# An RNN and an LSTM in one kernel: TensorE's program in a loop, and a copy moved behind h in VectorE's order

**Profile.** How to read it: one execution, slowest core, us unless ns; L and a number is a source line. 1 busy time by engine, 2 the same in 40 slices (tenths; PEclk the granted TensorE clock), 3 DMA queues, 4 the chain that set the end, 5 groups by cost and what they waited for, 6 DMA issues and landing times.

```text
span 630.9 us, 48609 instructions
## 1 busy us (share of the span) xinstructions
PE 488.7 (77%) x21286; PEld 416.2 (66%) x21286; DVE 448.3 (71%) x3111; ACT 366.2 (58%) x1795; POOL 69.1 (11%) x324
## 2 busy tenths in 40 slices
PE   7678877888778778777877877777777777777776
PEld 4667666767667667666766766666666666666664
DVE  5667767777767767776777777677667767666676
ACT  2556656656556556555656666556556556555563
POOL 1111111111011111111111111011010111111100
PEclk9999999999999999999999999999999999999999
DMA  8000000000000000000000000000000000000000
GB/s 278 30 7 9 10 7 8 10 8 9 8 7 10 8 7 10 8 7 9 10 7 9 9 7 9 10 7 9 9 8 9 9 7 10 7 9 9 7 9 7
DMA packets 11012, 9.94 MB, mean 16 GB/s; under 512 B 9632, under 2 KB 10416, under 8 KB 10416
## 3 DMA queue, kind: packets, MB, share of 16 engines
q1 hardware_dynamic: 10504, 6.83, 3.8%
q10 hardware_dynamic: 296, 0.01, 0.0%
HBM read 4.73 MB, written 2.10 MB: 11 GB/s over the span
## 4 chain that ended last, share of the span: by engine, by line
PE 45%; DVE 40%; issue 13%; DMA 1%; SPq 0%; ACT 0%
PE lstm_acc L426 40%; DVE gates L340 8%; DVE bank L325 7%; DVE o_z L330 6%; DVE terms L335 6%; DVE bank L340 6%; PE rnn_acc L426 5%; DVE lstm_z L325 5%; DVE lstm_h L351 3%; DMA lstm_wh<-lstm_wh_dram 1%; SPq L153 0%; DVE lstm_wh L315 0%; SPq L154 0%; SPq L155 0%; DVE rnn_z L310 0%
## 5 line engine op out<-in xcount | busy, mean ns | idle before, releaser
L426 PE MATMUL lstm_acc<-lstm_wh,lstm_h 128*8 128x96 f32 (+2 forms) x12288 | 299.6, 238 | 104.4 <-DVE lstm_h L351 80.2
L426 PEld LDWEIGHTS lstm_acc<-lstm_wh,lstm_h 128*8 128x8 f32 (+1 forms) x12288 | 243.1, 99 | 155.6 <-DVE lstm_h L351 117.5
L240 ACT ACTIVATE rnn_h<-rnn_z,rnn_b 128x8 f32<-128x8 f32 x512 | 126.0, 293 | 112.8 <-DVE rnn_z L310 112.8
L426 PE MATMUL rnn_acc<-rnn_wh,rnn_h 128*8 128x96 f32 (+3 forms) x4096 | 152.7, 247 | 15.3 <-issue 14.6
L325 DVE STREAM_TRANSPOSE bank<-lstm_acc 128x96 f32<-128x96 f32 x256 | 76.4, 298 | 98.7 <-PE lstm_acc L426 98.7
L426 PEld LDWEIGHTS rnn_acc<-rnn_wh,rnn_h 128*8 128x8 f32 (+3 forms) x4096 | 101.6, 100 | 24.6 <-issue 21.1
L184 POOL TENSOR_TENSOR x_in<-x_in,rnn_h 128x16 f32<-128x16 f32 x249 | 54.9, 220 | 530.1 <-ACT rnn_h L240 530.1
L426 PE MATMUL lstm_acc<-lstm_wx,x_in 128*32 128x96 f32 (+1 forms) x3072 | 93.3, 238 | 11.0 <-issue 10.9
L247 ACT ACTIVATE gates<-bank 128x24 f32<-128x24 f32 x256 | 48.7, 190 | 72.7 <-DVE bank L325 71.6
L426 PEld LDWEIGHTS lstm_acc<-lstm_wx,x_in 128*32 128x32 f32 x3072 | 77.7, 110 | 15.9 <-issue 15.2
L335 DVE SCALAR_TENSOR_TENSOR terms<-gates 128x16 f32<-128x16 f32 x512 | 86.0, 168 | 0.0
(11 more groups left out here) (35 smaller groups left out, 186.5 us busy)
## 6 DMA issues: line engine op xcount, KB each, us to landing
y_dram<-y_down SPq DMA_DIRECT2D x64, 32.0 KB, 1.5
x_down<-x_dram SPq DMA_DIRECT2D x1, 1888.0 KB, 10.2
lstm_wx<-lstm_wx_dram SPq DMA_DIRECT2D x1, 1024.0 KB, 7.5
lstm_wh<-lstm_wh_dram SPq DMA_DIRECT2D x1, 1024.0 KB, 9.2
rnn_wx<-rnn_wx_dram SPq DMA_DIRECT2D x1, 256.0 KB, 3.4
rnn_wh<-rnn_wh_dram SPq DMA_DIRECT2D x1, 256.0 KB, 3.2
x_down<-x_dram SPq DMA_DIRECT2D x1, 96.0 KB, 7.1
x_down<-x_dram SPq DMA_DIRECT2D x1, 64.0 KB, 2.1
```

What stands on the lines that cost most here:

```text
L240: nc.scalar.activation(rnn_h[:, (s + 1) % STEPS, k, cols(p + 1)], z[:, k, cols(p)], TANH, bias=rnn_b[:, k:k + 1]).then_inc(rnn_h_ready[k], 1)
L426: last = nc.tensor.matmul(acc[LANES * j:LANES * j + m, 0:moving.shape[-1]], stationary, moving, start=start, stop=True, skip_group_check=True,
```

**Old kernel.**

| | before |
|---|---|
| median of three runs, us | 632.67 (628.59 to 635.5) |
| the profiled execution, us | 632.73 |
| its span, us | 630.9 |
| granted TensorE clock (1.0 is full) | 1.0 |
| TensorE matmul busy | 488.7 us (77%) |
| TensorE weight loads busy | 416.2 us (66%) |
| VectorE busy | 448.3 us (71%) |
| ScalarE busy | 366.2 us (58%) |
| the chain that ended last | TensorE 45%, VectorE 40%, issue 13% |

**Reference program.**

```python
def rnn_step(prev_h, xw):                 # xw = x_t @ Wx + b
    return tanh(prev_h @ Wh + xw)

def lstm_step(prev_h, prev_c, xz_t):      # xz = x1 @ Wx + b, 4 gates
    ai, af, ao, ag = split(xz_t + prev_h @ Wh, 4)
    next_c = sigmoid(af) * prev_c + sigmoid(ai) * tanh(ag)
    next_h = sigmoid(ao) * tanh(next_c)
    return next_h, next_c

x1 = x + rnn(x, h0=cond, ...)
y = x1 + lstm(x1, h0=cond, c0=0, ...)
```

**Patch.** TensorE's program for the first 60 of 64 groups becomes a hardware loop of 30 passes; one pass holds two groups, which are 8 steps. The last four groups stay written out. Inside the loop the group number is an expression of the loop's register, and so are the values that its waits compare with (`t + 1` and the like in `lstm_step` and `rnn_step`). The programs of the other engines are not looped. In VectorE's order the second write of half 0's c (`update(0, gates[0][:, IFG])`) now stands behind `make_h(0, t, p)` instead of ahead of it.

```diff
+LOOP_GROUPS = GROUPS - 2 * RING
...
                     make_c(0, t)
                     make_terms(1, t)
                     make_c(1, t)
+                    make_h(0, t, p)
                     update(0, gates[0][:, IFG])
-                    make_h(0, t, p)
                     make_h(1, t, p)
...
             pe.wait_ge(lstm_wh_scaled, len(G_BLOCKS) * HALVES)
-            for g in range(GROUPS):
+            with pe.Fori(0, LOOP_GROUPS // RING) as n:
+                for r in range(RING):
+                    period(n * RING + r, r)
+            for g in range(LOOP_GROUPS, GROUPS):
                 period(g, g % RING, rnn_steps=T - LEAD - g * PHASES, next_lstm=g + 1 < GROUPS)
```

**After the run.** Faster: a run takes 8.7% less time than it did.

The kernel became faster: 577.47 us (median of 4 runs, 575.94 to 578.1) against 631.78 us for the kernel before (median of 4 runs), a ratio of 0.9135, interval 0.908 to 0.919. The granted TensorE clock was 1.0 in both profiles.

A forecast was written before the change was run, and what follows sets the result against it. The prediction took VectorE's chain and TensorE to alternate on the path, with TensorE also waiting for late instructions. It summed 632.7 - 45 - 13 + 14 + 10 = 599 us and predicted 600 us, range 575 to 690.

The forecast's parts named there:

- Late instructions: TensorE's queue: 54.3 us of waits without a releaser are its own instructions arriving late; the loop removes 45 us.
- The loop's body stays on the chip: TensorE's loop: its body, some 1,330 instructions, stays on the chip from pass to pass, the condition for removing 45 us.
- the way to slower: TensorE's loop: body does not stay, jumps add 41 us, computed waits 38: 699 us; over 1% slower given 0.30.
- 29 jumps at 0.49 us, 14 us: End of TensorE's loop body: 29 jumps back, each taken at 0.49 us, add 14 us.
- Computed waits at 0.04 us a step, 10 us: TensorE's loop: about four waits a step compare with computed values; one on the path at 0.04 us adds 10 us.
- h 0.07 us sooner in 191 steps, 13 us: VectorE, half 0: h ahead of the second write of c ends some 0.07 us sooner; over 191 waits, 13 us saved.

**Why the prediction was right.**

The main cause, outright: the written-out program of TensorE waited for its instructions, 54.3 us in all, and the loop keeps them on the chip. All 110 waits that make up the 54.3 us stand at the same place, give or take one instruction, in a run of 256 instructions, which is what one packet holds; and each ended 1.2 to 1.6 us after a packet had landed. With the loop alone, VectorE's order as before, they fell to 3.4 us, and the kernel took 583.56 us against 636.67 us; 16 packets were fetched where it had been 166.

The pace says the same. Written out, 166 packets took 630.9 us, 3.80 us each on average; with VectorE's new order alone 3.84 us each (637.8 us), and with 1,512 instructions left out, which made the kernel 18.3 us faster, 3.81 us each (160 packets, 610.0 us). The work of one such packet takes 3.51 us when its instructions are on the chip (582.1 us with the loop alone, over the same 166), and 3.47 us with the new order too (576.3 us). So the stream was slower than the chain by some 0.3 us a packet, and the waits without a releaser come to 0.33 us a packet.

- **Late instructions: I took TensorE's waits without a releaser for these, and 45 of 54.3 us to be removed.** Right, a little low: 50.2 us of these waits went, and the span fell by 54.6 us.
- **The loop's body stays on the chip.** I made this the condition, and it held: 8 steps (664 matmuls and as many weight loads, 1,328 instructions, and some 20 that compute values) were not fetched again, with no packet in that queue from 100 to 500 us. With 16 steps in the body (2,656) the packets came back, 189 of them, and the kernel took 716.77 us. That was the way to slower that I had named, at 699 us; I had put 1.4 us or more on a jump that must fetch, 41 us over 29 jumps, and 14 such jumps waited 3.87 to 4.51 us each, 58.6 us in sum. The Trainium skill (Runtime: NRT & Kernel Launch, Instruction fetch mechanics) gives TensorE's instruction memory as 2,048 instructions; the two runs lie on either side of it. It also names a window of two pages of instructions and a crossing that is mostly hidden. Here a jump back over five packets' worth fetched nothing, and the crossings had cost some 50 us: the measurement decides.
- **29 jumps at 0.49 us, 14 us.** This term was mis-sized: no such wait is left to carry it. All waits without a releaser in the whole run come to 4.1 us in 8 times, none of them between the first pass and the end of the loop, and behind 28 of the 29 jumps back TensorE stood ready and waited 0.29 to 0.30 us for h.
- **Computed waits at 0.04 us a step, 10 us.** Mis-sized too: TensorE starts 0.04 us after h, exactly as with constants. The trace has 570 register operations of 0.03 us each, and none of them lies in an idle stretch of TensorE: they run while matmuls that are already queued are busy, which I had allowed for all but one a step. In a program that is not kept on the chip they may not be free: two passes over a body of 120 steps took 668.92 us, 30.9 us more than the written-out kernel with the same order; three more packets and one jump explain about half of that, and the rest stays open.
- **h 0.07 us sooner in 191 steps, 13 us.** Wrong as an amount that is simply added. With the program written out the new order was worth nothing (638.07 us against 636.67 us, ratio 1.0013, interval 0.998 to 1.005): h came sooner and the instructions did not, and 68.6 us of waits for them stood in that profile. Under the loop the order adds some 6 us (583.56 to 577.47). The two ran on different occasions, and the intervals of their ratios to the kernel before overlap; but in the two profiles the mean step, from one h of half 0 to the next, falls from 2.205 to 2.179 us, and the 255 steps from the first to the last take 6.7 us less.

The size of the step's gain can be read in the timelines. Loop with the old order, the last c and h of half 0 (start us, us, instruction):

```profile
302.46 0.24 DVE L341 SCALAR_TENSOR_TENSOR gates<-terms 128x8 f32<-128x8 f32 x2
302.62 0.15 DVE L352 SCALAR_TENSOR_TENSOR lstm_h<-tanh_o,bank 128x8 f32<-128x8 f32 x1
```

The changed kernel, the same place:

```profile
301.99 0.16 ACT L260 ACTIVATE bank<-bank 128x8 f32<-128x8 f32 x1 [0.15 <-DVE bank L341]
302.06 0.17 DVE L341 SCALAR_TENSOR_TENSOR gates<-terms 128x8 f32<-128x8 f32 x1
302.18 0.16 DVE L352 SCALAR_TENSOR_TENSOR lstm_h<-tanh_o,bank 128x8 f32<-128x8 f32 x1
```

h starts 0.16 us after the c of half 1 in the old order (the first of the two instructions on L341) and 0.12 us after it in the new one: 0.04 us gained, not 0.07. I had reckoned from the end of the pair, but in the upper lines h starts 0.08 us ahead of that end. It can't come much sooner, since ScalarE's tanh of half 0 ends at 302.15 and h starts at 302.18.

The sum of what was measured, 631.8 - 50 - 6, is 576 us. My sum, 599 us, was too high by the 24 us that I had put on jumps and waits; the 7 us too many for the order and the 5 us too few for late instructions nearly cancel each other. So the mechanism was right and two of its costs were nothing: 577.47 us lies close to the lower end of my range, 575 to 690 us.

**What to carry to other kernels.**

Add up the waits that the profile gives to no releaser, and look whether they stand one packet of instructions apart, as all 110 did here. If so, the engine is fed too slowly. In this kernel, work taken off the path by VectorE's new order then brought nothing until the stream was cured, and leaving out instructions brought 18.3 us though most of their work lay in idle time. A loop cured it because its body stayed on the chip, which the packets of the queue show at once; a body twice as long turned 9% faster into 13% slower.

**What the runs showed of the hardware.**

- A written-out TensorE program received 256 instructions (16 KB) every 3.8 us or so, though the queue's packets fill under 2% of the DMA engines' span. In the kernel before, at each of the 110 waits, TensorE went on 1.2 to 1.6 us after a packet had landed; the packet itself took 0.9 to 1.4 us, and the following one started 1.0 to 2.6 us after TensorE had gone on. In the middle these are 1.4, 1.0 and 1.1 us, some 3.6 us in sum, against 3.5 us for the work of a packet.
- A jump back into a body that stays (1,328 instructions and some 20 that compute values) showed no cost; into one that does not (2,656 and some 40) it showed 3.87 to 4.51 us, and behind that idle stretch the granted clock was 0.50 where it had been 1.00.
- While TensorE's instructions arrived too slowly, an improved order on VectorE, with h of half 0 0.04 us sooner behind c, had no effect: ratio 1.0013.
